# One attention matrix per batch, a GpSimd residual add and an fp32 router in a post-layernorm block

## What was changed

Instead of projecting q, multiplying it by the key-value matrix, adding x and projecting by `p1_w`, the kernel folds `Wq`, the key-value matrix, the identity and `p1_w` into one 128 x 128 matrix per batch (`fold_q`, `make_map`, `mix`), which is split and applied to x (`project_1`). k and v stay fp32 and whole; k gets its gain and shift before the product. `residual` goes: ScalarE copies the emptied `y_ps` into `z_out`, and GpSimd adds it to an fp32 copy of `xn` at step 6 of the next batch (`add_y`; VectorE for the last batch). The router multiplies that fp32 copy. The places in the steps, the prologue's loads, the setup work and `WARM` change with this.

```diff
-    WARM = (32, 16, 10, 7, 3, 22, 6, 9)
+    WARM = (30, 4, 2, 3, 7, 3, 22, 6, 9)
...
-            turn_weights=(1, AMID), kv_proj_0=(2, AMID), kv_proj_1=(2, AMID), q_proj=(3, AMID),
-            k_t_v=(12, AMID), turn_y=(13, BEHIND), attend=(15, AMID), project_1=(17, BEHIND),
-            residual_1=(20, BEHIND), project_2=(20, BEHIND), turn_cen=(21, AMID),
-            turn_xn=(25, BEHIND), router=(27, BEHIND))
+            turn_weights=(1, AMID), kv_proj_0=(2, AMID), kv_proj_1=(2, AMID),
+            k_t_v=(11, AMID), fold_q=(12, BEHIND), mix=(13, BEHIND), turn_y=(13, AMID),
+            project_1=(14, BEHIND),
+            residual_1=(17, BEHIND), project_2=(17, BEHIND), turn_cen=(19, AMID),
+            turn_xn=(23, BEHIND), router=(25, BEHIND))
...
-            sp.dma_start(proj_f, proj).then_inc(s_proj, 16)
+            sp.dma_start(proj_f[:, W_KV], proj[:, KO:KO + 2 * C]).then_inc(s_proj[0], 16)
...
-            def residual(b, side):
-                wait(pe, s["z"], b)
-                pe.matmul(y_ps[:, :], centre[:, :], xn_hi[side][:, :], start=True, stop=False)
-                pe.matmul(y_ps[:, :], centre[:, :], xn_lo[side][:, :], start=False, stop=False)
-
             def down(b, side, step):
+                if step == 0:
+                    wait(pe, s["ytaken"], b)
...
-            def q_proj(n):
-                wait(pe, s["comb"], n)
-                w = slice(QO, QO + C)
-                three(A[2][:, :], proj_hi[:, w], proj_lo[:, w], x_hi[:, :], x_lo[:, :])\
-                    .then_inc(s["qp"], 1)
...
                 for t in range(NT):
-                    for part in (K_HI, K_LO):
-                        pe.matmul(A[0][:, 0:2 * C + 2], kn[:, t, part], kn[:, t, ONES.start:V.stop],
-                                  start=(t == 0 and part == K_HI),
-                                  stop=(t == NT - 1 and part == K_LO))
-                for t in range(NT):
-                    last = pe.matmul(A[1][:, 0:2 * C], ones_r[:, :], kn[:, t, V],
+                    last = pe.matmul(A[0][:, 0:C + 2], kn[:, t, K], kn[:, t, ONES.start:V.stop],
                                      start=(t == 0), stop=(t == NT - 1))
...
-            def attend(n):
-                for name in ("kvmhi", "kvmlo", "qhi", "qlo"):
-                    pe.wait_ge(s[name], n + 1)
-                three(A[1][:, :], kvm_hi[:, :], kvm_lo[:, :], q_hi[:, :], q_lo[:, :])\
-                    .then_inc(s["attp"], 1)
+            def fold_q(n):
+                pe.wait_ge(s["kvm"], n + 1)
+                pe.matmul(A[1][:, 0:P + 2], kvm[:, :], w_q[:, :], start=True, stop=True)\
+                    .then_inc(s["fold"], 1)
+
+            def mix(n):
+                pe.wait_ge(s["map"], n + 1)
+                pe.matmul(A[0][:, 0:P], att_map[:, 0:P], w_1[:, :], start=True, stop=True)
+                pe.matmul(A[0][:, P:P + 2], w_1[:, :], att_map[:, P:P + 2], start=True, stop=True)\
+                    .then_inc(s["mix"], 1)
 
             def project_1(n):
...
+                pe.wait_ge(s["mixhi"], n + 1)
+                pe.wait_ge(s["mixlo"], n + 1)
+                three(A[1][:, :], mix_hi[:, :], mix_lo[:, :], x_hi[:, :], x_lo[:, :])\
                     .then_inc(s["p1p"], 1)
...
             def router(n, side):
+                pe.wait_ge(s["xnz"], n + 1)
                 for t in range(NT):
-                    tok = slice(t * P, (t + 1) * P)
-                    o = A[2][:, t * E:(t + 1) * E]
-                    pe.matmul(o, xn_hi[side][:, tok], proj_hi[:, w], start=True, stop=False)
-                    pe.matmul(o, xn_lo[side][:, tok], proj_hi[:, w], start=False, stop=False)
-                    last = pe.matmul(o, xn_hi[side][:, tok], proj_lo[:, w], start=False, stop=True)
+                    last = pe.matmul(A[2][:, t * E:(t + 1) * E], z[side][:, t * P:(t + 1) * P],
+                                     w_gate[:, :], start=True, stop=True)
...
+            def add_y(b, side):
+                pool.wait_ge(s["ytaken"], b + 1)
+                flat = z_out[:, :, :].rearrange("p t c -> p (t c)")
+                pool.tensor_tensor(z[side][:, :], z[side][:, :], flat, ALU.add).then_inc(s["z"], 1)
...
+            def take_xn(n, side):
+                act.wait_ge(s["xnt"], n + 1)
+                wait(act, s["zsq"], n - 1)
+                act.copy(z[side][:, :], A[0][:, :]).then_inc(s["xnz"], 1)
...
+            def split_mix(n):
+                act.wait_ge(s["mix"], n + 1)
+                act.copy(mix_hi[:, :], A[0][:, 0:P])
...
+            def rest_mix(n):
+                dve.wait_ge(s["mixhi"], n + 1)
+                dve.tensor_tensor(mix_lo[:, :], A[0][:, 0:P], mix_hi[:, :], ALU.subtract)\
+                    .then_inc(s["mixlo"], 1)
```

More of the change, by code:

```diff
@@ L107, in post_ln_block @@
         b_2c = sb("b_2c", [P, 1])
-        ident = sb("ident", [P, P])
+        unit = sb("unit", [P, P + 2])
+        ident = unit[:, 0:P]
         centre_f = sb("centre_f", [P, P])
-        centre = sb("centre", [P, P], f32r)
         centre2 = sb("centre2", [P, P], f32r)
         ones_f = sb("ones_f", [P, P])
-        ones_r = sb("ones_r", [P, P], f32r)
         blocks = sb("blocks", [P, NH, HD])
-        m_kv, m_k, m_v, m_1 = [sb(f"m_{i}", [P, P]) for i in range(4)]
+        m_g, m_o, m_b = [sb(f"m_{i}", [P, P]) for i in range(3)]
         xt = sb("xt", [P, T])
@@ L130, in post_ln_block @@
         rs = sb("rs", [P, NK + 2 * NT])
[L132 to L135, removed]
+        kn = sb("kn", [P, NT, 2 * C + 2])
+        K, ONES, V = slice(0, C), slice(C, C + 2), slice(C + 2, 2 * C + 2)
         k_tot = sb("k_tot", [P, 1])
[L137 to L143, removed]
+        w1, kvm = sb("w1", [P, P]), sb("kvm", [P, P])
+        att_map = sb("att_map", [P, P + 2])
+        mix_hi, mix_lo = sb("mix_hi", [P, P], f32r), sb("mix_lo", [P, P], f32r)
+        mix_b = sb("mix_b", [P, 1])
+        ffn_hi, ffn_lo = sb("ffn_hi", [P, T], f32r), sb("ffn_lo", [P, T], f32r)
         xn_hi = [sb(f"xn_hi{i}", [P, T], f32r) for i in range(2)]
@@ L166, in post_ln_block @@
         hid_lo = [sb(f"hid_lo{i}", [P, T], f32r) for i in range(S)]
-        z = sb("z", [P, T])
+        z = [sb(f"z{i}", [P, T]) for i in range(2)]
         z_out = sb("z_out", [P, NT, C])
+        spare = z_out[:, :, :].rearrange("p t c -> p (t c)")
+        proj_f, wq_t, diag = z[1][:, 0:PW], spare[:, 0:P], spare[:, P:3 * P]
         gate_ps = [ps("gate_ps0"), ps("gate_ps1")]
@@ L175, in post_ln_block @@
         kv = [A[i][:, :].rearrange("p (t c) -> p t c", t=2) for i in range(2)]
[L176 to L181, removed]
+        ffn = A[1][:, :]
+        s_proj = [sem("proj_kv_in"), sem("proj_rest_in")]
+        s_cols, s_rows, s_x, s_store = [sem(n) for n in ("cols_in", "rows_in", "x_in", "stored")]
+        s_w1, s_wq, s_wgate = sem("project_1_in"), sem("query_in"), sem("router_in")
+        s_diag, s_krow, s_turned = sem("diagonals_set"), sem("key_rows_made"), sem("query_turned")
+        s_fold = sem("query_and_key_rows_copied")
         s_stage = [sem(f"stage_in{i}") for i in range(3)]
@@ L190, in post_ln_block @@
         s_phi, s_plo, s_pc = sem("proj_hi_ready"), sem("proj_lo_ready"), sem("proj_centred")
-        names = ("xhi xlo kvp kvb qp qhi qlo ksq ksum kn knhi knlo ktv kt1 kt2 kt3 kt4 "
-                 "kt5 kt6 ktot kvm kvmhi kvmlo attp att atthi attlo p1p ffn ffnhi ffnlo p2p "
+        names = ("xhi xlo kvp kvb ksq ksum kr knv kg knk ktv ktot kt1 kt2 kvm fold map mix mixhi "
+                 "mixlo p1p ffn ffnhi ffnlo p2p "
                  "cen cent csq xntok xnt xnhi xnlo rtp th score gmax gtop gpad gleft gon mask "
-                 "ktop keps tsum kpad tinv kleft pick combt combp comb z zt zcopy zsq zout "
+                 "ktop keps tsum kpad tinv kleft pick combt combp comb z zt zcopy zsq zout ytaken xnz "
                  "zhalf").split()
@@ L232, in banks @@
             if step in SPARE:
-                return A[0], A[1]
+                return (A[0], A[1]) if step == 0 else (A[1], A[2])
             k = (usual.index(step) + side * len(usual)) % 2
@@ L296, in load_x @@
             def load_x(n):
-                wait(sp, s["att"], n)
+                wait(sp, s["xlo"], n)
                 sp.dma_start(xt[:, :], x_t[n, :, :]).then_inc(s_x, 16)
@@ L353, in gate_up @@
                     wait(pe, s_silu, banks_before(b, step))
+                elif step > 0 and not last:
+                    pe.wait_ge(s["ffnlo"], b + 2)
                 three(g[:, :], *weights(0, step), xn_hi[side][:, :], xn_lo[side][:, :])\
@@ L357, in gate_up @@
                     wait(pe, s_prod, banks_before(b, step))
-                elif step > 0 and not last:
-                    pe.wait_ge(s["attlo"], b + 2)
+                elif step > 0:
+                    wait(pe, s["zcopy"], b)
                 three(u[:, :], *weights(1, step), xn_hi[side][:, :], xn_lo[side][:, :])\
                     .then_inc(s_up, 1)
-            def residual(b, side):
-                wait(pe, s["z"], b)
```

(128 more changed lines are left out.)

263 lines of the change are left out of this document (95 added, 168 removed).

## What the kernel has to compute

```python
qkv = x @ qkv_w.T + qkv_b                        # q, k, v: 16 heads of 8
k, v = layernorm(k, kn_g, kn_b), layernorm(v, vn_g, vn_b)   # over the 8 of a head
kv = einsum('bhqd,bhqe->bhde', k, v) / Q * temperature + attn_bias
att = einsum('bhqd,bhde->bhqe', q, kv) + x
a = gelu(att @ p1_w.T + p1_b) @ p2_w.T + p2_b + x
x = layernorm(x + a)                             # xn below
scores = sigmoid(x @ gate_w.T) + gate_bias       # 64 experts; top 4 of 8 groups, top 6 experts
routed = sum over experts of comb * ((silu(x @ eg) * (x @ eu)) @ ed)
out = layernorm(x + shared(x) + routed)
```

## Where the time went without the edit

| | |
|---|---|
| time, median of 3 runs | 684.38 us (684.28 to 684.58) |
| profiled execution, own time / span | 685.71 us / 683.9 us |
| busy share of the span | PE 97%, PEld 80%, DVE 81%, ACT 62%, POOL 67% |
| chain that ended last, by engine | PE 90%, DVE 6%, issue 1%, ACT 1%, DMA 1% |
| busy in 300 to 400 us | PE 100.00, DVE 87.49, ACT 63.64, POOL 71.01 us; PE clock 1.00 |
| busy in 20 to 30 / 30 to 40 us | PE 9.11 / 9.65, DVE 8.79 / 8.60 us |
| busy in 50 to 60 us | PE 6.00, DVE 8.85 us |
| first `residual` matmul (L365) of batches 0 and 7 | at 66.2 and 613.4 us |
| transposes of batch 0's expert weights per token (L472) | start at 57.61 us, after 3.97 us of idle PE |

### Its profile

One profiled execution on the slowest core, in us unless ns is written; L12 is line 12 of the kernel. 1 busy time (PEld: TensorE's weight loads), 2 busy tenths in 40 slices (PEclk: granted clock), 3 DMA queues, 4 the chain that ended last, 5 costly groups with the idle time before them and its releaser, 6 DMA issues.

```text
span 683.9 us, 11325 instructions
## 1 busy us (share of the span) xinstructions
PE 663.6 (97%) x3049; PEld 543.8 (80%) x3049; DVE 552.8 (81%) x1261; ACT 423.1 (62%) x867; POOL 461.1 (67%) x279
## 2 busy tenths in 40 slices
PE   6997999999999999999999999999999999999995
PEld 5776888888888888878888888878888888888883
DVE  5898976998779977889779977889769987786675
ACT  4355576556766576556765667565775567655663
POOL 4656777576665857657676776657775766677782
PEclk7999999999999999999999999999999999999998
DMA  6420000000010000100000000100001000000000
GB/s 221 145 84 1 1 16 1 1 1 2 0 32 1 1 0 1 33 0 0 0 31 0 0 0 0 32 1 0 0 0 32 0 0 0 16 1 0 1 17 15
DMA packets 7156, 11.88 MB, mean 17 GB/s; under 512 B 576, under 2 KB 4672, under 8 KB 7104
## 3 DMA queue, kind: packets, MB, share of 16 engines
q1 hardware_dynamic: 6816, 11.04, 5.0%
q10 hardware_dynamic: 288, 0.30, 0.2%
HBM read 9.25 MB, written 2.10 MB: 17 GB/s over the span
## 4 chain that ended last, share of the span: by engine, by line
PE 90%; DVE 6%; issue 1%; ACT 1%; DMA 1%; DVEq 0%; SPq 0%; ACTq 0%
PE y_ps L331 9%; PE y_ps L329 9%; PE y_ps L330 9%; PE gate_ps L330 8%; PE gate_ps L329 8%; PE up_ps L329 8%; PE gate_ps L331 8%; PE up_ps L331 8%; PE up_ps L330 8%; PE a_ps L329 2%; PE a_ps L330 2%; PE a_ps L331 2%; PE a_ps L404 1%; DMA xt<-x_t_in 1%; DVE work L1207 1%
## 5 line engine op out<-in xcount | busy, mean ns | idle before, releaser
L804 POOL TENSOR_TENSOR work<-work,comb 128x512 f32<-128x512 f32 x255 | 428.3, 1684 | 186.2 <-DVE work L874 182.3
L586 ACT ACTIVATE work<-gate_ps 128x512 f32<-128x512 f32 x248 | 149.0, 601 | 161.0 <-PE gate_ps L331 159.7
L874 DVE TENSOR_TENSOR work<-work,up_ps 128x512 f32<-128x512 f32 x248 | 169.4, 683 | 81.0 <-ACT work L586 76.9
L889 DVE TENSOR_TENSOR hid_lo<-work,hid_hi 128x512 fp32r<-128x512 f32 x264 | 194.6, 737 | 0.1
L596 ACT CAST hid_hi<-work 128x512 fp32r<-128x512 f32 x264 | 162.9, 617 | 1.8 <-DVE work L883 1.7
L329 PE MATMUL y_ps<-hid_hi,moe_hi 128*128 128x512 f32 x264 | 105.2, 399 | 0.5 <-DVE hid_lo L889 0.3
L331 PE MATMUL y_ps<-hid_hi,moe_lo 128*128 128x512 f32 x264 | 104.3, 395 | 0.0
L330 PE MATMUL y_ps<-hid_lo,moe_hi 128*128 128x512 f32 x264 | 103.2, 391 | 0.0
L329 PE MATMUL gate_ps<-xn_hi,moe_hi 128*128 128x512 f32 x248 | 99.3, 400 | 0.0
L330 PE MATMUL gate_ps<-xn_lo,moe_hi 128*128 128x512 f32 x248 | 98.5, 397 | 0.0
L329 PE MATMUL up_ps<-xn_hi,moe_hi 128*128 128x512 f32 x248 | 98.1, 396 | 0.0
(11 more groups left out here) (183 smaller groups left out, 835.1 us busy)
## 6 DMA issues: line engine op xcount, KB each, us to landing
work<-moe_w_in SPq DMA_DIRECT2D x9, 704.0 KB, 4.2
xt<-x_t_in SPq DMA_DIRECT2D x8, 256.0 KB, 2.7
out<-z_out SPq DMA_DIRECT2D x8, 256.0 KB, 2.2
shared<-proj_in SPq DMA_DIRECT2D x1, 352.0 KB, 3.0
row<-rows_in ACTq DMA_DIRECT2D x1, 288.0 KB, 6.2
col<-cols_in ACTq DMA_DIRECT2D x1, 7.0 KB, 3.2
```

Of the source, the lines that this page charges most:

```text
L586: act.activation(silu[step % S], banks(side, step)[0][:, :], ACT.Silu)\
L804: pool.tensor_tensor(hid[k], hid[k], comb[:, :], ALU.mult).then_inc(s_scaled, 1)
L874: dve.tensor_tensor(hid[slot(side, step)], silu[step % S], banks(side, step)[1][:, :], ALU.mult).then_inc(s_prod, 1)
L889: dve.tensor_tensor(hid_lo[step % S][:, :], hid[k], hid_hi[k][:, :], ALU.subtract)\
```

## On the chip

The kernel now needs 1.0% more time.

The changed kernel took 691.37 us (median, 690.35 to 691.53) against 684.33 us for the kernel before: a ratio of 1.0102, 95% interval 1.0085 to 1.0120. It is slower by 1%, where a gain of 17 us had been forecast. The profiled execution took 691.53 us, with a span of 689.8 us; the profiled spans of the two kernels lie 5.9 us apart, their medians 7.0.

What follows compares the result with a forecast made beforehand. TensorE, busy 100 of 100 us in the steady part, was taken as the bound: 684.4 - 15.4 (seven periods) - 0.5 (last batch's residual) + 3 (waits) - 4.5 (prologue) = 667.0 us, range 660 to 674 us.

Steps and rivals of the forecast that it cites:

- That is 4.55 us: TensorE, each batch: q_proj, attend, residual, key-value and router matmuls leave (4.55 us), fp32 matmuls add 2.3 us; balance 2.2 us.
- I take 3 us off in all: Whole kernel: 3 us of the gain given up for waits, from GpSimd's lateness and the split of the mixed matrix.
- the split of the mixed matrix: Step 14 of a batch: it must finish within one down projection; a wait near 0.4 us was expected.
- GpSimd ... falls 1.3 us behind at step 6 and catches up: GpSimd has 0.37 us free a step; the residual add puts it 1.3 us behind, made up in four steps.
- should about bear: ScalarE's copy, two steps after the add at step 6, was expected to about tolerate GpSimd being 1.3 us behind.
- The step itself: Ordinary step of TensorE matmuls: no change in its length was forecast; a 512-column matmul was priced at 0.23 us.
- I expect 4.5 us less: Prologue, a VectorE chain: splits of k, q and att and most of 2.32 us of constants leave, saving 4.5 us.
- 2.32 us of constants: Prologue, VectorE: setup of constants, most of whose 2.32 us was expected to leave the chain.
- the forecast for the seven periods (-12.4): Seven batch periods: 15.4 us less TensorE work, against 3 us of waits.
- The 1.67 us on which the forecast priced the add: GpSimd, step 6: add_y was expected to take about as long as a scaling, 1.67 us.

## Afterwards

### Why the prediction was wrong

The main cause: the change took the work off TensorE that it was meant to take, but TensorE then waited for VectorE, 1.69 us in a plain batch, at three hand-overs (keys to the key-value product 0.28 us, key-value matrix to the fold 0.81 us, rest of the mixed matrix to its use 0.60 us). With nothing but two of VectorE's short operations placed earlier, the kernel took 684.0 us instead of 691.4. Part of VectorE's lateness comes from GpSimd; the other large part of the loss is where tiles begin in SBUF. By step of the prediction:

- **"That is 4.55 us" removed from TensorE a batch, 2.3 us added.** Right in kind. The fp32 matmuls appear as two records each, about 0.1 us apart, as estimated. The key-value product, the fold, the mix and the router cost 1.00, 0.33, 0.46 and 0.89 us, with the 0.08 to 0.09 us by which the first 512-column matmul behind each is longer than its pitch: 2.7 us. The old router had such 0.08 us too, which the 4.55 left out. So the balance is 0.3 us a batch worse than forecast, 2 us in all. The Trainium skill, FP8 and Floating Point Precision, section "TensorE Precision Notes", gives true fp32 as four passes through the array; the trace shows two records a matmul and cannot tell passes, for the single 64-column fp32r matmuls of the router before lay just as far apart, 0.11 us.
- **"I take 3 us off in all" for waits.** This is the step that failed. It priced one hand-over (the split of the mixed matrix, put near 0.4 us, measured 0.60) and missed the two before it. The waits were about 7 x 1.69 = 11.8 us, and 1.6 us more where a pass of the two-batch loop begins. VectorE has no place in this sum. Its busy share before, 81 to 87 of 100 us, looked like slack; in the stretch from the summing of squares to the key-value product the timeline after shows it with no idle time at all, and the key-value matrix was queued behind a subtraction that stood for 1.19 us. The rest of the mixed matrix was late though VectorE was idle: it was queued behind a product that waited 1.70 us for ScalarE, while its own input lay ready for 1.9 us.
- **"GpSimd ... falls 1.3 us behind at step 6 and catches up", which ScalarE's copy "should about bear".** Along that path the add cost less than feared: GpSimd started the next scaling 0.9 us late and had idle time again before the one after it. What was missed is the other effect of the same add: a VectorE subtraction with both operands in SBUF stood for 1.59 us instead of 0.69, to the add's end and beyond. With the add undone and the residual back on TensorE the kernel took 687.6 us, 3.8 us less, despite 3.7 us of matmuls more: the add cost about 7.5 us and saved 3.7. And a 128 x 128 operation in the assembly of the key-value matrix stood for 1.12 us behind GpSimd's scaling; with an operand of it in PSUM it took 0.36 us and the kernel 685.9 us. These gains overlap with that of the earlier places and do not add up.
- **The step itself was taken as unchanged.** It grew from 2.080 to 2.107 us. Over 264 steps that is 7.1 us. The cause is shown: with 32 unused bytes put ahead of the same tiles in the kernel before, and no instruction changed, the step went to 2.107 us and the kernel from 684.3 to 690.4 us. Moving them back in the changed kernel alone took the step to 2.085 us and gave only 1.9 us; the waits for VectorE before the key-value product grew by 0.2 us in a plain batch, so VectorE set the pace there. Nothing in the diff's logic shows this effect; it follows from widths of 130 columns.
- **"I expect 4.5 us less" in the prologue.** Batch 0's weighting (the transposes of its expert weights) started 1.2 us earlier. The sum counted 2.32 us of constants as work that leaves, but 2.2 of them were a cast that stood beside a weight split of GpSimd (2.41 us, where its twin took 0.21). The stand did not leave, it met another operation: one setup product, 0.28 us long in itself, stood for 3.20 us beside GpSimd's first weight split. With it placed ahead of that split and the key-value assembly reading PSUM, the start came 3.8 to 4.1 us earlier than before the change. About 0.8 us of such differences has no known cause: two kernels with the same prologue started at 56.4 and 55.6 us.

In the profiled executions the terms close: 6.2 us (step length over seven periods) + 2.1 (fp32 matmuls) + 8.8 (waits above the 3 us allowed) + 1.6 (loop passes) = 18.7 us, against 18.8 us between the forecast for the seven periods (-12.4) and the measured +6.4. The prologue adds 3.3 us, the last batch and the tail about 1.2. The 6.2 is a product, 231 steps of 0.027 us; in the kernel before with the 32 bytes the seven periods grew by 4.3 us only, since the two that begin a pass did not. And the medians lie 1.1 us further apart than the profiled spans, which this account does not cover.

With the residual back on TensorE and the other causes taken away (tiles moved by 32 bytes, two short operations earlier, the key-value assembly reading PSUM, two setup products earlier) the kernel took 677.6 us, not 667. What remains can only be argued: 3.7 us of residual matmuls, 2 us of fp32 matmuls above the forecast, and 0.64 us in each of six batches, 3.8 us, where TensorE waits for ScalarE's SiLU, which stands behind the GELU and its two table loads of 1.28 us. Which of the tiles (xn, hid, comb or z) must begin at a multiple of 64 bytes was not separated; they were moved together.

### What to carry to other kernels

Price a change on the bounding engine together with the engine that feeds each new hand-over: look in the timeline whether that engine has idle time in the very stretch, whatever its busy share, and put short operations on the way to the bounding engine ahead of long ones and ahead of those that wait for a third engine. Before work goes to GpSimd, list VectorE's operations beside it that read two operands from SBUF, and casts from SBUF to SBUF; an assembly step whose one operand was moved to PSUM was no longer held up (0.36 us for 1.12). Do not book the length of a record as work that can be saved before a twin of it shows the same length. When tiles are added or resized, compare the start addresses of the operands that TensorE streams: in a kernel that TensorE fills, 32 bytes cost 0.9%.

### What the hardware showed unexpectedly

- The start-to-start time of 512-column fp32r matmuls depends on where their data begin: 2.080 us for nine when the tiles begin at a multiple of 64 bytes, 2.107 us when they begin 32 bytes past one, both at a granted clock of 1.00. By the tiles' order and sizes it was the same at 32 past a multiple of 128 (the kernel before with the gap) and at 96 (the changed kernel).
- A two-SBUF-operand VectorE operation that starts beside a running two-input operation of GpSimd ends only after GpSimd's: 0.69 us became 1.59, 0.28 became 3.20. A cast with one SBUF input did the same once (2.41 us, its twin 0.21). The records show such an operation as busy, not as waiting: the 264 subtractions of `hid_lo`, the same in both kernels, are 194.6 us of busy time before and 217.4 after, while VectorE as a whole has fewer instructions and 559.1 us in place of 552.8.
- The stand goes both ways. GpSimd's 128 x 512 fp32 scaling took 1.68 us in most steps, where a subtraction of VectorE with two SBUF operands had begun 0.16 to 0.17 us before it; without one it took 1.29 us, as long as its add of the same shape (1.30). The 1.67 us on which the forecast priced the add was thus 0.4 us too long.
